# Expert up-projections and tanh one slot ahead of the VectorE products, in a patch-embedding, scan and mixture-of-experts kernel

## What was changed

TensorE's `expert_up` and ScalarE's `expert_tanh` get a table of their own, `PE_UP`, one slot below `UP`. VectorE's `expert_mul`, GpSimd's `expert_weigh` and TensorE's `expert_down` keep their slots.

```diff
 UP = [10] + list(range(12, 12 + E))
 DOWN = [u + 1 for u in UP]
+PE_UP = [9] + list(range(11, 11 + E))
...
                 for k in range(EX):
-                    if post and slot == UP[k]:
+                    if post and slot == PE_UP[k]:
                         expert_up(i - 1, k, pre, not pre)
...
                 for k in range(EX):
-                    if post and slot == UP[k]:
+                    if post and slot == PE_UP[k]:
                         expert_tanh(i - 1, k)
```

## The computation

```python
h1 = jnp.einsum('td,eid->tei', x2, w1)
h3 = jnp.einsum('td,eid->tei', x2, w3)
h = jax.nn.silu(h1) * h3                              # 128 inner units for each expert
y = jnp.einsum('tei,edi,te->td', h, w2, cw)           # cw: routing weight of a token for an expert
z = jax.nn.silu(x2 @ sw1.T) * (x2 @ sw3.T) @ sw2.T    # the shared expert
return (y + z).reshape(B, S, D)
```

## The kernel as it stood

| what | value |
|---|---|
| time, median of 3 runs | 899.13 us (897.78 to 900.15) |
| time of the profiled execution | 899.52 us |
| its span in the trace | 897.7 us |
| busy share: TensorE matmul | 65% |
| busy share: VectorE | 78% |
| busy share: ScalarE | 53% |
| busy share: GpSimd | 73% |
| mean granted TensorE clock | 0.753 of full speed |

### Its profile

How to read it: one execution, slowest core, us unless ns; L and a number is a source line. 1 busy time by engine, 2 the same in 40 slices (tenths; PEclk the granted TensorE clock), 3 DMA queues, 4 the chain that set the end, 5 groups by cost and what they waited for, 6 DMA issues and landing times.

```text
span 897.7 us, 10675 instructions
## 1 busy us (share of the span) xinstructions
PE 580.1 (65%) x2794; PEld 309.8 (35%) x2794; DVE 700.1 (78%) x1015; ACT 479.1 (53%) x719; POOL 655.5 (73%) x547
## 2 busy tenths in 40 slices
PE   2345313486957595559776795769575955695487
PEld 2122101233533353225532462335333532253245
DVE  6526997598899878997899888988899788887133
ACT  3496575565466556746567556654675562432121
POOL 0108679876997699878988698869976998789112
PEclk9655655577976798788957796679757985599589
DMA  9131232113521262225322253233212422141021
GB/s 345 57 107 77 78 141 71 55 58 120 188 88 54 79 216 72 89 78 188 117 88 78 95 175 89 76 119 118 82 47 78 158 71 88 70 162 57 0 72 41
DMA packets 42897, 90.67 MB, mean 101 GB/s; under 512 B 5568, under 2 KB 28480, under 8 KB 41568
## 3 DMA queue, kind: packets, MB, share of 16 engines
q1 hardware_dynamic: 42848, 90.18, 30.1%
HBM read 85.57 MB, written 3.54 MB: 99 GB/s over the span
## 4 chain that ended last, share of the span: by engine, by line
DVE 26%; issue 25%; PE 19%; POOL 17%; ACT 6%; DMA 3%; SPq 2%; DVEq 1%; POOLq 1%; ACTq 0%
POOL hc L1529 7%; PE pf L707 6%; POOL work L1549 5%; PE pf L528 4%; POOL ya L1538 3%; DVE pb L1164 3%; PE pg L528 2%; DVE stats L1088 2%; DVE hs L1172 2%; PE pf L565 2%; DVE pb L1167 2%; DVE pf L1105 1%; SPq L456 1%; PE pf L644 1%; PE pf L643 1%
## 5 line engine op out<-in xcount | busy, mean ns | idle before, releaser
L1529 POOL TENSOR_TENSOR hc<-hs,cg 128x512 f32<-128x512 f32 x192 | 254.2, 1324 | 129.8 <-DVE hs L1172 126.5
L1172 DVE TENSOR_TENSOR_SCAN hs<-decay,pb 128x512 f32<-128x512 f32 x192 | 234.4, 1221 | 44.3 <-ACT decay L927 15.4
L1538 POOL TENSOR_TENSOR ya<-ya,hc 128x512 f32<-128x512 f32 x192 | 250.7, 1306 | 15.5 <-POOL hc L1529 0.7
L626 PE MATMUL pb<-bc,sel 96*128 96x512 bf16 x128 | 64.0, 500 | 136.4 <-DVE hs L1172 131.8
L707 PE MATMUL pf<-w,work 128*128 128x192 f32 x576 | 119.7, 355 | 17.1 <-POOL work L1549 14.2
L707 PEld LDWEIGHTS pf<-w,work 128*128 128x128 f32 x576 | 101.3, 203 | 40.7 <-POOL work L1549 31.8
L1549 POOL TENSOR_TENSOR work<-work,cwg 128x512 f32<-128x512 f32 x64 | 81.2, 1270 | 35.3 <-DMA cwg<-cw_home 18.4
L927 ACT ACTIVATE decay<-dt,a_neg 128x504 f32<-128x504 f32 x128 | 89.4, 704 | 23.7 <-DVE hs L1172 14.1
L1164 DVE TENSOR_TENSOR pb<-pb,ut 128x512 f32<-128x512 f32 x128 | 87.7, 685 | 8.9 <-PE pb L626 6.1
L819 ACT ACTIVATE xn<-h,shift,rstd 128x192 f32<-128x192 f32 x68 | 31.7, 536 | 76.7 <-POOL shift L1506 76.7
L528 PE MATMUL pf<-x_parts,w_hi 128*128 128x512 f16 x240 | 71.7, 411 | 0.2 <-DVE work L1258 0.2
(11 more groups left out here) (194 smaller groups left out, 1131.8 us busy)
## 6 DMA issues: line engine op xcount, KB each, us to landing
cg<-c_home SPq DMA_DIRECT2D x64, 512.0 KB, 3.7
cg<-c_home SPq DMA_DIRECT2D x128, 128.0 KB, 3.9
cwg<-cw_home SPq DMA_DIRECT2D x32, 512.0 KB, 4.3
xs<-in_x_dram SPq DMA_DIRECT2D x8, 1536.0 KB, 7.4
out_dram<-h SPq DMA_DIRECT2D x8, 384.0 KB, 2.7
work<-in_w_dram SPq DMA_DIRECT2D x2, 1152.0 KB, 11.8
w<-in_w_dram SPq DMA_DIRECT2D x1, 864.0 KB, 14.6
cg<-in_in_w_dram SPq DMA_DIRECT2D x1, 704.0 KB, 7.9
```

The source lines that it names most:

```text
L626: last = mm(dst[:], sel[:, n, :], bc[par][:, :], start=True, stop=True)
L1172: v.tensor_tensor_scan(hs[u % H_RING], decay[u % A_RING], b[:], 0.0, ALU.mult, ALU.add).then_inc(s_h_ready, 1)
L1529: g.tensor_tensor(hc[u % Y_RING], hs[u % H_RING], cg[slot][:, j, :], ALU.mult).then_inc(s_hc_ready, 1)
L1538: g.tensor_tensor(dst, dst, hc[u % Y_RING], ALU.add).then_inc(s_y_added, 1)
```

## Timing with the edit

The edit hardly moved the run time (-0.29%).

| | before | after |
|---|---|---|
| time, median of 20 runs each | 898.72 us (897.21 to 901.3) | 896.40 us (894.81 to 898.01) |
| ratio | | 0.9971 (95% interval 0.9963 to 0.9979) |
| profiled execution | 899.52 us | 895.79 us |
| its span | 897.7 us | 894.0 us |

The change makes the kernel 2.3 us faster, 0.3%. Single runs of one kernel spread over 3 to 4 us, so the two traced executions differ by more (3.7 us) than the medians do.

A forecast was written before the change was run, and what follows sets the result against it. GpSimd was taken to bound the expert slots in both orders, so only its idle time could be gained: a mean of 0.7 us over seven bodies, 5 us in all, giving 894.3 us, range 891 to 898.5.

The forecast's parts named there:

- what bounds the expert slots: Expert slots: GpSimd sets the pace at 3.81 us a slot, idle only at the first weighed expert (0.44 and 0.59 us).
- the size of that gain: Seven bodies with experts: at most GpSimd's idle time, 1.03 us in one body; mean 0.7 us, 5 us in all.
- the landing of the routing weights' DMA: First weighed expert: in the last body 0.22 us of idle time stays; the other bodies lose 0.1 to 0.2 us.
- the risk: Expert slots: TensorE stays longer at low clock, spread after 413, each body loses about 0.7 us: 904 us; slower 0.09.
- the gain should be kept: End of the expert slots (last weighing, last down-projection, next embedding) follows GpSimd, so the 5 us should be kept.

## Afterwards

### Why the prediction was right in direction and in range, and gave twice the size

The forecast was 894.3 us, about 5 us less than before; measured were 896.4 us, 2.3 us less.

- **Right: what bounds the expert slots.** The prediction said that GpSimd sets the pace there, and that it stands idle only around the first weighed expert, behind VectorE, which waits for expert 1's tanh. After the change that idle time is zero in all seven bodies of the loop. With expert 1's lead alone the kernel took 895.69 us, like the full change. With every lead but that one it took 899.10 us, as before, but that run proves less than it seems: in its trace the idle time was gone in five of the seven bodies, because TensorE's clock rose there 2.3 to 2.6 us after expert 0's down-projection began, instead of 4.3 to 5.2 us, and those bodies lost 0.6 to 1.4 us ahead of the experts.
- **Too low: the size of that gain.** A mean of 0.7 us a body was taken, 5 us in all (7 x 0.7 = 4.9, which from 899.1 gives 894.2 and not the 894.3 stated), because the landing of the routing weights' DMA was expected to keep part of the idle time. It kept none, not in the last body either; the idle time removed adds up to 6.2 us.
- **Not borne out: the risk.** It was that TensorE stays at the low clock behind ten matmuls and the next unit's spread comes too late. In the trace of the change the clock mostly rose earlier than the prediction took it to (in body 3 at 406.4 instead of 409.9). Where it did not, nothing was lost: in body 1 it rose 4.6 us after the up-projection began, with expert 1's lead alone the up-projection of body 3 ran wholly at the low clock (0.51 over 5.4 us), and in both GpSimd had no idle time at the first weighed expert.
- **Wrong: "the gain should be kept".** This is the step that failed. The prediction followed the gain to the end of the expert slots and took it that everything behind would just come earlier. TensorE's clock did not. In slots 6 to 8 of the next body VectorE waits for TensorE's projection of the next chunk's B and C rows. That burst starts after 3.8 to 7.2 us of idle TensorE, at the low clock (bodies 2 to 6), and the last two matmuls that the copy needs come at its end. In body 5 of the kernel before, the clock rose 2.8 us after the burst's start and these matmuls were fast; after the change the burst started 2.7 us earlier on the span, the clock rose at the same time (577.1 and 577.2), 5.4 us into the burst, and they were not. VectorE's wait for the copy went from 0.54 to 1.16 us there, and all bodies but the last were 0.3 to 0.8 us late by slot 12, 3.4 us in all. About 2.8 us of this is the clock, in bodies 2 to 6; in body 1 0.4 us is a DMA that landed later.

The main cause of the measured outcome is thus: 6.2 us of GpSimd's idle time removed in the expert slots, and 3.4 us of it given back, mostly (2.8 us) because TensorE's clock was low in a burst elsewhere. The forecast's two errors, a gain put too low and a loss put at nothing, pull in opposite ways, so it came nearer than its parts.

The second half is shown, not only read from one pair of traces. The first evidence is an experiment: with 14 extra matmuls ahead of that burst, which put it at the full clock in both orders (bodies 2 to 6), the new order takes 892.72 us and the old one 898.73 us, 6.0 us apart, and the loss between slots 7 and 8 of these bodies is gone (at most 0.02 us each). Were the loss a property of the new order itself, it would have stayed. The second is the burst in bodies 2 to 6 of the four kernels without extra matmuls, twenty in all: where the clock rose within 3.4 us of the first matmul (seven), VectorE's step came after 5.70 to 5.80 us; where it rose after 3.9 to 4.5 us (four), after 5.99 to 6.28 us; where it rose after 5.0 us or more (nine), after 6.44 to 6.47 us. One burst with expert 1's lead alone and one with every other lead are among the seven.

The Trainium skill, "TensorE: Matmul & The Clock Gate", Part 1, says that "the default state is throttled, and activity releases the throttle". The trace of body 5 agrees: 0.50 at the start of the burst after an idle stretch, 1.00 when the extra matmuls run ahead of it.

What stays open: why the rise kept its time on the span while the burst came 0.9 to 2.8 us earlier, and whether it does so in every execution, for one execution of each kernel was traced. With expert 1's lead alone the rises stood elsewhere (in body 5 at 575.5, 4.1 us into the burst), and the step took 5.72 to 6.47 us, changing from body to body. The mean granted clock of single runs after the change went from 0.750 to 0.766, so their clock did not run alike. Part of the spread between runs may come from there; no run shows it.

### What to carry to other kernels

A wait taken out of one stage can move later bursts of TensorE against the rises and falls of its clock, so before a gain is added up over a loop, look for the next place where another engine waits for a TensorE burst that starts from idle, and price that burst at either clock. When a change brings about half of what the removed idle time says, lay the starts of a regular instruction (here the scans) beside each other, body by body: the place where the gain goes shows at once. Filling an idle stretch of TensorE with matmuls that nobody reads is a cheap test of that cause, and here also a gain, but only with the order that has something to lose there: 896.4 to 892.7 us, against 898.7 us as before with the old order, whose burst then waited 1.5 us for a DMA.

### What the runs showed of the hardware

The time from TensorE's restart to the rise of its granted clock was not constant: with nearly unbroken matmuls it was 2.6 us (500.72 to 503.3, body 4 of the kernel with every lead but expert 1's), 4.5 us at the same place in body 6 of that kernel (from 689.97), and 5.4 us in the burst for the B and C rows in body 5 after the change (571.72 to 577.1). At that burst, in bodies 2 to 6, it was 2.8 to 3.4 us before and 4.2 to 5.6 us after, and on the span the rise came at the same times, to 0.1 us, in both traces. A forecast that takes the time from burst to rise from a trace of the kernel before holds only as long as the burst stays where it was.
